# Zero fills moved to later stages, and a fused update stage that works group by group and runs on into the second experts

### Which function is being tuned?

```python
def _L0_gnn_ref(inputs, weight, edge_src, edge_dst, edge_vals):
    x = inputs @ weight
    msgs = edge_vals[:, None] * x[edge_src]
    return relu(segment_sum(msgs, edge_dst, num_segments=3125))

def _L0_ffn_ref(h, gate_w, gate_b, w1, b1, w2, b2):       # E = 8, D = 256, F = 1024
    probs = softmax(x @ gate_w + gate_b)
    idx, prb = argmax(probs), max(probs)
    pos = rank of the token among those of its expert
    buf = zeros((E, C, D)).at[idx, where(pos < C, pos, C)].set(x, mode='drop')
    ybuf = relu(buf @ w1 + b1) @ w2 + b2                  # per expert
    return nan_to_num(ybuf[idx, minimum(pos, C - 1)] * (prb * (pos < C)))

def _L1_gnn_ref(h, edge_index, edge_attr, eW1, eb1, eW2, eb2, nW1, nb1, nW2, nb2, ln_gamma, ln_beta):
    m = relu(concat([h[src], h[dst], edge_attr]) @ eW1 + eb1) @ eW2 + eb2
    agg = segment_sum(m, dst)
    h_upd = relu(concat([h, agg]) @ nW1 + nb1) @ nW2 + nb2
    return layer_norm(h + h_upd, ln_gamma, ln_beta)

def _L1_ffn_ref(x, gamma, beta, Wr, br, W1, b1, W2, b2):  # E = 8, top 2, H = 512
    xn = layer_norm(x, gamma, beta)
    top_vals, top_idx = top_k(xn @ Wr + br, 2)
    w = softmax(top_vals)
    return sum over the two experts e of w_e * (gelu(xn @ W1[e] + b1[e]) @ W2[e] + b2[e])

x = x + _L0_gnn_ref(layernorm(x), ...)
x = x + _L0_ffn_ref(layernorm(x), ...)
x = x + _L1_gnn_ref(layernorm(x), ...)
x = x + _L1_ffn_ref(layernorm(x), ...)
```

### What was edited?

The zeros of BUF0 are written in node update 0, those of BUF1 and Y1 in the first experts' stage, in seven parts behind the loads of the experts' weights. In the update stage the last group of four becomes two groups of two; VectorE does each step for all tiles of a group before the next step; the square roots, the reciprocals and the reading of the logits are done once for each group; output products go to three banks instead of two; ranks move to another bank; the first sums have buffers of their own, and the loads are ordered anew. The second experts' code is unchanged but stands in the same block as the update stage, with waits for the tables, the scatters and the weights in place of the stage change.

```diff
@@ first stage, sync engine
-                sp.wait_ge(a_zero, 1)
-                for buf, rows in ((BUF0, TRASH0), (BUF1, ROWS1)):
-                    flat = buf[0:rows, :].rearrange("(p r) d -> p (r d)", p=P)
-                    width = flat.shape[1]
-                    for a in range(0, width, 1024):
-                        sp.dma_start(flat[:, a:min(a + 1024, width)], zeros[:, 0:min(1024, width - a)]).then_inc(zero_fill, 16)
                 sp.wait_ge(h0_out, 16 * NG)
@@ node_update0, sync engine
-                flat = Y1.rearrange("(p r) d -> p (r d)", p=P)
-                width = flat.shape[1]
-                for a in range(0, width, 1024):
-                    sp.dma_start(flat[:, a:min(a + 1024, width)], zeros[:, 0:min(1024, width - a)]).then_inc(y_zero, 16)
+                flat = BUF0[0:TRASH0, :].rearrange("(p r) d -> p (r d)", p=P)
+                for a in range(0, flat.shape[1], 1024):
+                    sp.dma_start(flat[:, a:a + 1024], zeros[:]).then_inc(zero_fill, 16)
@@ experts0, sync engine
-                with sp.Fori(0, E // 2 - 1) as i:
-                    for a in range(2):
-                        n = 2 * i + (2 + a)
-                        hold(sp, d_y, NS * n + NS + 1)
...
+                def fill(part):
+
+                    for buf, done in ((BUF1[0:ROWS1, :], x_zero), (Y1, y_zero)):
+                        flat = buf.rearrange("(p r) d -> p (r d)", p=P)
+                        width = flat.shape[1]
+                        for k, a in enumerate(range(0, width, 1024)):
+                            if k % (E - 1) == part:
+                                sp.dma_start(flat[:, a:min(a + 1024, width)], zeros[:, 0:min(1024, width - a)]).then_inc(done, 16)
+                fill(0)
+                for n in range(2, E):
+                    a = n % 2
+                    sp.wait_ge(d_y, NS * n + NS + 1)
+                    sp.dma_start(xin[a], BUF0[n * ESLOT:(n + 1) * ESLOT, :].rearrange("(s p) n -> p s n", p=P)).then_inc(d_x[a], 16)
+                    sp.dma_start(w1s[a], io["L0_ffn_w1"][n, :, :].rearrange("(c p) f -> p c f", p=P)).then_inc(d_w[a], 16)
+                    sp.dma_start(w2s[a], io["L0_ffn_w2"][n, :, :].rearrange("(f p) n -> p f n", p=P)).then_inc(d_w[a], 16)
+                    fill(n - 1)
@@ update stage: groups, buffers
-        TILES = [[0]] + [list(range(a, a + 4)) for a in range(1, NT, 4)]
+        TILES = [[0]] + [list(range(a, a + 4)) for a in range(1, NT - 4, 4)] + [[NT - 4, NT - 3], [NT - 2, NT - 1]]
...
-        HS = [SCR[:, 6144 + k * D:6144 + (k + 1) * D] for k in range(6)]
-        diag = SCR[:, 7680:7680 + GW]
+        HS = [SCR[:, 6144 + k * D:6144 + (k + 1) * D] for k in range(4)]
+        diags = [SCR[:, 7168 + k * GW:7168 + (k + 1) * GW] for k in range(2)]
...
-        SUM_B = XTRA[:, 3 * DM:4 * DM]
+        SUM_B = [EDGE[:, k * DM:(k + 1) * DM] for k in range(4)] + [XTRA[:, 3 * DM:4 * DM]] * (NT - 4)
+        OUT_BANKS = (6, 7, 1, 6)
@@ update stage, sync engine
                 def sums_b(n):
-                    sp.wait_ge(v_fold, n)
+                    if n > 4:
+                        sp.wait_ge(v_fold, n)
...
-                    if n >= 2 and n % 2 == 0 and n <= 2 * E:
+                    if n > 4 and n % 2 == 0 and n <= 2 * E:
                         expert_weights(n // 2 - 1)
+                    if n == 5:
+                        expert_weights(0)
+                        expert_weights(1)
...
+                experts1_sync(sp)
@@ update stage, tensor engine
                     pe.wait_ge(s_relu, 4 * g + 4)
                     for k, n in enumerate(tiles):
-                        if n > 1:
-                            pe.wait_ge(v_y, n - 1)
+                        if k == 3:
+                            pe.wait_ge(v_y, n - 2)
+                        elif k < 2 and g:
+                            pe.wait_ge(v_y, end_of(g - 1))
                         for f in range(4):
-                            m = nc.tensor.matmul(BANKS[6 + n % 2][:, 0:D], HID[:, f, k * P:(k + 1) * P], nW2s[:, f, :], start=f == 0, stop=f == 3)
+                            m = nc.tensor.matmul(BANKS[OUT_BANKS[k]][:, 0:D], HID[:, f, k * P:(k + 1) * P], nW2s[:, f, :], start=f == 0, stop=f == 3)
                         m.then_inc(g_out, 1)
                         if k == 0 and len(behind) == 4:
                             logits(behind[3], 3)
-                rank(LAST - 1)
+                    if g:
+                        rank(g - 1)
...
+                experts1_tensor(pe)
@@ update stage, scalar engine (deviations2 alike)
-                def deviations(n):
-                    s = n % 4
-                    act.wait_ge(v_mv1, n + 1)
-                    nc.scalar.activation(sd1[:, s:s + 1], mv1[:, s, 1:2], ACT.Sqrt, bias=eps[:, 0:1]).then_inc(s_std1, 1)
+                def deviations(g):
+                    t, k = slot_of(TILES[g][0]), len(TILES[g])
+                    act.wait_ge(v_mv1, end_of(g))
+                    at = slice(t, t + k)
+                    nc.scalar.activation(sd1[:, at], mv1[:, at, 1], ACT.Sqrt, bias=eps[:, 0:1]).then_inc(s_std1, 1)
...
                     for i in range(2):
                         if g and i == 0:
+                            deviations(g - 1)
                             act.wait_ge(g_hid, 4 * g)
-                        both(behind, i)
                         act.wait_ge(g_agg, 2 * g + (i + 1))
                         nc.scalar.activation(GT[:, i, 0:w], BANKS[i][:, 0:w], ACT.Copy).then_inc(s_gt, 1)
+                    if g:
+                        deviations2(g - 1)
...
+                experts1_scalar(act)
@@ update stage, GpSimd
+                pool.wait_ge(x_zero, 16 * -(-ROWS1 * D // (P * 1024)))
                 for n in TILES[0] + TILES[1]:
                     add_rows(n)
-                for g in range(2, LAST + 1):
-                    add_rows(first_of(g))
-                    add_rows(first_of(g) + 1)
-                    scatter(g - 2)
-                    add_rows(first_of(g) + 2)
-                    add_rows(first_of(g) + 3)
-                scatter(LAST - 1)
+                for g in range(1, LAST + 1):
+                    scatter(g - 1)
+                    for n in TILES[g + 1] if g < LAST else ():
+                        add_rows(n)
                 scatter(LAST)
-                for k in range(len(XN)):
-                    pool.wait_ge(q_done[k], 32 * len(range(k, NT, len(XN))))
-                pool.wait_ge(h_big, 16 * (2 * E + 2))
+                experts1_gpsimd(pool)
@@ update stage, vector engine
-                def both(n, q, extra):
...
+                def outputs(g, ks):
+                    for k in ks:
+                        a_sum(TILES[g][k], k)
+                    for k in ks:
+                        b_stats(TILES[g][k])
+                    for k in ks:
+                        c_aggregate(TILES[g][k])
+
+                def updated(g):
+                    e_invert(g)
+                    for step in (f_centre, lambda n: g_update(n, g), h_stats, i_aggregate):
+                        for n in TILES[g]:
+                            step(n)
+
+                def router_rows(g):
+                    for n in TILES[g]:
+                        l_centre(n)
+                    k_invert(g)
+                    for n in TILES[g]:
+                        m_rows(n, g)
...
                 for g, tiles in enumerate(TILES):
                     ahead = TILES[g + 1] if g < LAST else []
                     further = TILES[g + 2] if g + 1 < LAST else []
-                    for k in range(len(tiles) + 1):
...
+                    outputs(g, (0,))
+                    if g:
+                        read_logits(g - 1)
+                        members(g - 1)
+                    outputs(g, range(1, len(tiles)))
+                    if g:
+                        positions(g - 1)
+                    updated(g)
+                    for n in further[:1]:
+                        fold(n)
+                    router_rows(g)
+                    for n in further[1:2]:
+                        fold(n)
+                    for n in ahead if g else TILES[1][3:]:
+                        rows(n)
+                    for n in further[2:]:
+                        fold(n)
+                    if g + 2 <= LAST:
+                        diagonal(g + 2)
+                read_logits(LAST)
                 members(LAST)
                 positions(LAST)
...
+                dve.sem_inc(tables, 1)
+                experts1_vector(dve)
+
         with nc.Block() as block:
             update1(block)
-
-        end_phase()
...
+        def experts1_sync(sp):
+            sp.wait_ge(tables, 1)
+            for k in range(len(XN)):
+                sp.wait_ge(q_done[k], 32 * len(range(k, NT, len(XN))))
+            with sp.Fori(0, T1 // UT) as i:
...
+        def experts1_tensor(pe):
+            pe.wait_ge(tables, 1)
+            pe.wait_ge(h_big, 16 * (2 * E + 2))
...
```

(223 more changed lines are left out.)

252 lines of the change are left out of this document (54 added, 198 removed).

### What did one profiled run look like?

How to read it: one execution, slowest core, us unless ns; L and a number is a source line. 1 busy time by engine, 2 the same in 40 slices (tenths; PEclk the granted TensorE clock), 3 DMA queues, 4 the chain that set the end, 5 groups by cost and what they waited for, 6 DMA issues and landing times. The chain is left out here.

```text
span 2412.1 us, 28838 instructions
## 1 busy us (share of the span) xinstructions
PE 1932.6 (80%) x5806; PEld 966.0 (40%) x5807; DVE 1095.3 (45%) x2313; ACT 679.6 (28%) x1181; POOL 1083.4 (45%) x1159
## 2 busy tenths in 40 slices
PE   0079899989990899968699999999958887399960
PEld 0033333333370566634333333333335454266640
DVE  4033223223261000076588888888724566244433
ACT  0033333333360222233233333333312121122210
POOL 1067777777723000053477766766511342211126
PEclk9975555555585899989799999999979999599985
DMA  7923333333387223168799999999874340122114
GB/s 259 401 81 102 102 101 102 101 102 102 102 331 285 96 104 104 61 237 317 188 265 262 259 254 270 262 266 251 221 193 120 109 140 33 50 64 64 62 53 143
DMA packets 180014, 399.19 MB, mean 165 GB/s; under 512 B 30729, under 2 KB 75379, under 8 KB 179563
## 3 DMA queue, kind: packets, MB, share of 16 engines
q0 software_dynamic: 64288, 194.84, 28.5%
q1 hardware_dynamic: 115308, 202.99, 26.7%
q10 hardware_dynamic: 351, 0.64, 0.1%
HBM read 267.35 MB, written 104.78 MB: 154 GB/s over the span
## 5 line engine op out<-in xcount | busy, mean ns | idle before, releaser
L525 PE MATMUL banks<-SCR 128*128 128x257 f32 x832 | 490.6, 697 | 52.1 <-ACT SCR L490 40.9
L479 POOL DMA_INDIRECT SCR<-h_rows,src_items x416 | 409.9, 985 | 249.9 <-SPq L534 123.5
L1117 POOL DMA_INDIRECT SCR<-src_proj,src_items x416 | 401.1, 964 | 213.4 <-DVE SCR L1175 90.6
L1198 PE MATMUL banks<-SCR 128*128 128x512 f32 x832 | 388.0, 609 | 16.4 <-DVE SCR L1162 14.1
L525 PEld LDWEIGHTS banks<-SCR 128*128 128x128 f32 x832 | 202.8, 303 | 339.3 <-ACT SCR L490 339.3
L1147 ACT ACTIVATE SCR<-SCR 128x1024 f32<-128x1024 f32 x208 | 219.9, 1057 | 366.4 <-DVE SCR L1175 366.4
L490 ACT ACTIVATE SCR<-SCR,w_items 128x256 f32<-128x256 f32 x416 | 211.6, 509 | 329.2 <-DMA SCR<-h_rows,src_items 329.2
L1175 DVE TENSOR_TENSOR SCR<-SCR,banks 128x1024 f32<-128x1024 f32 x208 | 253.4, 1218 | 25.6 <-DMA SCR<-src_proj,src_items 17.5
L515 DVE TENSOR_TENSOR BIG<-BIG,banks 64x257 f32 x208 | 87.6, 421 | 363.8 <-PE banks L525 360.6
L1198 PEld LDWEIGHTS banks<-SCR 128*128 128x128 f32 x832 | 150.2, 191 | 251.9 <-issue 184.1
L1209 PE MATMUL banks<-SCR,zeros 128*64 128x512 f32 x832 | 201.4, 605 | 0.0
(11 more groups left out here) (277 smaller groups left out, 2093.3 us busy)
## 6 DMA issues: line engine op xcount, KB each, us to landing
expert_in<-zeros SPq DMA_DIRECT2D x61, 512.0 KB, 5.3
expert_out<-zeros SPq DMA_DIRECT2D x53, 512.0 KB, 6.2
BIG<-in_L_ffn_w SPq DMA_DIRECT2D x16, 1024.0 KB, 9.9
SCR<-in_attr_t SPq DMA_DIRECT2D x104, 128.0 KB, 4.4
XTRA<-in_dst_row SPq DMA_DIRECT2D x104, 128.0 KB, 5.1
SCR<-dst_proj SPq DMA_DIRECT2D x104, 128.0 KB, 6.7
BIG<-zeros SPq DMA_DIRECT2D x25, 512.0 KB, 4.1
XTRA<-BIG SPq DMA_DIRECT2D x100, 128.0 KB, 2.4
```

What stands on the lines that cost most here:

```text
L479: nc.gpsimd.indirect_dma_start(out=rows0[:, n % R0, :], out_offset=None, in_=H0, in_offset=bass.IndirectOffsetOnAxis(ap=src_items[:, n:n + ...
L525: mm = nc.tensor.matmul(BANKS[slot][:, 0:257], S0[:, slot, t * P:(t + 1) * P], msg0[:, (slot * TPG + t) % NMSG, :], start=t == 0, stop=t = ...
L1117: nc.gpsimd.indirect_dma_start(out=f_rows[:, n % R1, :], out_offset=None, in_=PROJ, in_offset=bass.IndirectOffsetOnAxis(ap=src_items[:, n: ...
L1198: mm = nc.tensor.matmul(BANKS[t], f_cat[:, slot, t * P:(t + 1) * P], f_rhs[:, slot, :], start=True, stop=True)
```

### How fast was the old version?

| | |
|---|---|
| median of 3 runs | 2414.59 us (2412.34 to 2417.97) |
| the profiled execution's own time | 2413.98 us |
| its span | 2412.1 us |
| PE busy | 1932.6 us (80%) |
| DVE busy | 1095.3 us (45%) |
| POOL busy | 1083.4 us (45%) |
| first stage, then edge sum 0 | 0 to about 120, to about 677 us |
| node update 0, router 0 | about 677 to 747, to 800 us |
| first experts | about 800 to 1025 us |
| projection and edge sum 1 | about 1025 to 1745 us |
| update stage | about 1745 to 2097 us |
| second experts, combine | about 2097 to 2340, to 2412 us |

### What did the forecast say?

TensorE was taken to bound the first experts' stage, transfers alone the two places the fills leave. Terms 78 + 20 - 3 + 15 + 6 + 22 = 138 us gave 2276 us; predicted 2274, range 2238 to 2306.

### What happened to the run time?

The edit saved 5.9% of the run time.

The changed kernel takes 2273.65 us (median of 4 runs, 2268.78 to 2276.66) against 2414.11 us before: ratio 0.9414, 95% interval 0.9394 to 0.9434, so 140.5 us less. The profiled execution after took 2268.78 us, the shortest of its runs; its span is 2267.1 us, 145.0 us under the span before.

A forecast was written before the change was run, and what follows sets the result against it.

The forecast's parts named there:

- Opening stage: Opening stage, 40 to 120 us: without the zero fills only the row store's end and stage change remain; about 78 us saved.
- Node update 0: Node update 0: transfers outlast TensorE's work until about 747 us; with only 4 MB of fills staying, about 20 us saved.
- First experts: First experts' stage: two 28 MB buffers of fills, about 139 us, should just fit in about 225 us; 3 us charged.
- starved weights: Rival, first experts: fills delay weights, TensorE falls to 1.2 GHz, stage takes twice 225 us; about 2500 us; slower 0.03.
- Group loop of the update stage: Update stage: three banks and new order return most of 26.0 us of TensorE waits, grouped chain adds latency; 15 us net.
- Start of the update stage: Start of the update stage: the earlier sums save about 6 us.
- End of the update stage: Update stage's end: two tiles in the last group, fewer scatters and no stage change save about 22 us.

### Why was the prediction right, and which term was mis-sized?

The kernel became faster by 140.5 us (2414.11 to 2273.65), and the main cause is the zero fills: with the fills alone moved and everything else as before the kernel took 2321.16 us instead of 2415.27, 94.1 us less. The remaining 47.5 us between that run and the changed kernel come from the update stage and its exit. The forecast of 2274 us (its sum gave 2276) came within 1 us by luck: one term was half of what it measured, most others were somewhat too large, and the two traces lie 145.0 us apart where the medians lie 140.5 apart.

- **Opening stage, forecast 78 us, measured 77.0.** Before, the sync engine issued 62 fills from 37.8 to 116.7 us, in step with the queue (about 5.3 us from issue to landing), and no engine could leave the stage until it was through. The first table step came at 120.0 us, now at 43.0. The bytes were not the price: with the same 62 fills issued in the next stage, beside its gathers, the stretch from the first table step through that stage took 551.2 us instead of 554.9, and the kernel 2332.38 us in one run. The Trainium skill, "DMA: Bandwidth & Descriptors", section "Issuing engines are not separate DMA queues", says that transfers started by different engines run on the same 16 DMA engines and interleave. The trace of that run agrees: 17 gathers went out in 20 us beside fills at 414 GB/s. The loss that the gathers could have had by this did not come.
- **Node update 0, forecast 20 us, measured 18.2.** The same cause: the 54 fills of the expert output buffer outlasted the stage's work; the 8 fills that stand there now don't.
- **First experts, forecast a loss of 3 us, measured 0.1.** The fills take the transfer engines' whole time there (405 GB/s, share 1.03), yet TensorE stays at 50 of 50 us, as each expert's weights are asked for an expert ahead and before the next part of the fills. The last fill was issued at 889 us, 41 us before the stage ended. TensorE's waits inside the stage stayed at 1.4 us, so neither starved weights nor a lower clock behind them came.
- **Group loop of the update stage, forecast 15 us, measured 28.8: the mis-sized term.** The forecast took 26.0 us of TensorE's waits for VectorE's sums as what could come back, and charged 11 us for latency that the grouped chain would add. The 26.0 us did come back in full, and most of the charge came too: waits for VectorE's routing steps, sums and rows rose from 0.4 to 9.3 us, 8.9 us more. Two gains were left out: TensorE's busy time fell by 7.7 us, and its waits at the start of the first group of four, which the profile puts down to nothing, fell from 7.9 to 3.7 us. The loop as one stretch, before and after:

```profile
1783.84:2042.73 258.89, 220.04 (x742) 128.12 (x741) 131.97 (x435) 49.45 (x123) 70.18 (x74) 0.94 0.38 109
```

```profile
1682.80:1912.89 230.09, 212.32 (x808) 134.05 (x806) 127.82 (x427) 45.93 (x100) 76.22 (x88) 0.98 0.47 133
```

  TensorE's idle time fell by 21.1 us (258.89 - 220.04 = 38.9, 230.09 - 212.32 = 17.8), and its busy time by 7.7 us although it has more instructions. The output products, by form, before and after:

```profile
L1424 PE MATMUL banks<-SCR 128*128 128x256 f32 x200 | 56.4, 439 | 26.5 <-DVE SCR L1559 26.0 <-ACT SCR L1487 0.5
```

```profile
L1574 PE MATMUL banks<-SCR 128*128 128x256 f32 x200 | 46.1, 383 | 1.1 <-ACT SCR L1636 1.1
```

  The same 200 products cost 439 ns each before and 383 after. Before, the clock stood at the 1.2 GHz level for 33.5 us of the loop, in eight dips; five of them, 20.5 us in all, began within 1 us of the end of a wait of 4.1 to 4.7 us for the sums. After, it stood there for 10.2 us in two. The Trainium skill, "TensorE: Matmul & The Clock Gate", section "HAM oscillation — how this bites in real kernels", tells of a loop whose waits for transfers throttle the clock each time, so that the work behind each wait starts slowly. This trace agrees, for waits on VectorE. Shorter waits did less: with two output banks in the changed kernel, one of five waits of 2.0 to 3.1 us had a dip behind it.

  How much hangs on the third bank: with the changed kernel put back on two output banks the loop took 244.5 us and the kernel 2289.47. So the third bank gives 14.4 of the 28.8 us, and the other changes of the loop 14.4. TensorE waited 13.4 us for the sums in that run instead of 26.0, since VectorE's new order puts less work between a group's first and second sum: 5.0 to 6.4 us from one to the other, against 6.6 to 8.1 before. With two banks the fourth product of a group of four waits for this second sum; the last two groups, of two tiles, have no such wait.

  VectorE's two longest waits before, and the same waits after, were these:

```profile
DVE key_items L1594 <- ACT key_items L1456: 48.1, 11, 6.8
DVE SCR L1559 <- PE banks L1424: 44.2, 7, 16.7
```

```profile
DVE SCR L1703 <- PE banks L1574: 54.5, 8, 10.3
DVE key_items L1742 <- ACT key_items L1609: 6.1, 2, 5.1
```

  Before, VectorE's chain stopped eleven times for a tile's square root on ScalarE, 48.1 us in all; with one root for a group 6.1 us are left. That looks like the gain, but the traces don't bear it out: these stops lay behind the second sum, TensorE did not wait for the third and fourth in the loop, and VectorE still caught up and waited 44.2 us for products (54.5 after). The single root, the earlier ranks and the smaller last groups were not tried one by one.
- **Start of the update stage, forecast 6 us, measured 4.7.**
- **End of the update stage, forecast 22 us, measured 19.2 to the second experts, 15.1 after a loss that the forecast lacked.** The table is ready 5.3 us earlier behind the last product and the experts start 13.9 us earlier behind the table. With the update stage and the second experts again in blocks of their own, the second part is 15.8 us instead of 6.1, so 9.6 us belong to the stage change that was left out; the other 4.2 (20.0 - 15.8) are put down to the shorter tail of scatters, which was not tried alone. But GpSimd's drain at the next exit, an instruction that the profile doesn't count as work, grew from 4.63 to 8.71 us, and combine starts 4.1 us later.

The terms of the forecast give 138 us; by the first and last instructions of each stage in the two traces they measured 77.0, 18.2, -0.1, 28.8, 4.7 and 19.2, less 4.1 for the drain, 143.7 us, with 1.3 us of small differences to the 145.0 us between the two spans.

### What carries over to other kernels?

Work of a queue that nothing needs soon must not stand in front of a stage's exit: look for stretches where no engine works and one queue runs at its full rate, and issue those transfers in a stage that is bound by an engine and longer than they are, behind the loads that this stage needs. A wait inside TensorE's loop is worth more than its own length when the granted clock falls behind it, so price it with the products that run slowly after it. A long stop of another engine is worth nothing by itself: look whether TensorE waits for what stands behind it. When two stages are joined, look at the next exit: what the first exit did may only have moved there.

### What did the runs show of the hardware?

- Zeros written from the on-chip memory kept the transfer engines full: 403 to 406 GB/s in the opening stage before, where nothing else ran, and 397 to 414 GB/s, all traffic counted, beside the gathers of edge sum 0, with shares of 1.01 to 1.03.
- GpSimd's drain at the exit of a block took about 0.083 us for each transfer that it had issued there, in four blocks: 2.10 us for 25, 4.13 for 50, 4.63 for 56, 8.71 for 106. It is no general rule. In the edge sums, with 416 gathers each, and in combine, with 50, the drain's record begins while GpSimd is still issuing its last gathers and is 18.7 to 19.0, 10.9 to 11.3 and 10.4 to 10.6 us long; it ends 3.6 to 3.8, 7.6 and 4.6 to 4.9 us behind the last of them.
- In edge sum 0 the clock stayed mostly at the 1.2 GHz level although TensorE was hardly idle: from 120 to 140 us of the changed kernel it was busy 18.33 of 20 us at a granted clock of 0.54. Over the stage's 542 us the granted clock was 0.54 before and 0.59 after, and the stretch from the first table step to its end took 554.9 us both times.
